# Segment attention in an audio tower: two 64x64 matmuls per tile in place of one with a block-diagonal operand

**Profiler page.** How to read it: one execution, slowest core, us unless ns; L and a number is a source line. 1 busy time by engine, 2 the same in 40 slices (tenths; PEclk the granted TensorE clock), 3 DMA queues, 4 the chain that set the end, 5 groups by cost and what they waited for, 6 DMA issues and landing times.

```text
span 49.6 us, 1123 instructions; the slowest of 8 cores (47.8 to 49.6 us)
## 1 busy us (share of the span) xinstructions
PE 42.9 (86%) x254; PEld 33.0 (67%) x254; DVE 32.1 (65%) x130; ACT 24.0 (48%) x67; POOL 14.9 (30%) x40
## 2 busy tenths in 40 slices
PE   0488993899999998999999999999999999599700
PEld 0213820599699885988999999989987974145300
DVE  0730082062679289999999959529978999657610
ACT  0000029466679368401989899793034009682200
POOL 1788400002907500570000520000520688760000
PEclk9999999999999999999999999999999999999955
DMA  0298799999500000000000000000000000000083
GB/s 0 45 199 100 183 307 218 249 310 290 132 9 0 13 7 0 7 0 0 0 0 0 0 0 0 0 0 0 13 0 7 0 0 7 0 0 0 33 317 125
DMA packets 2502, 3.19 MB, mean 64 GB/s; under 512 B 240, under 2 KB 1792, under 8 KB 2496
## 3 DMA queue, kind: packets, MB, share of 16 engines
q1 hardware_dynamic: 2464, 3.10, 23.1%
q0 software_dynamic: 32, 0.02, 0.9%
HBM read 2.53 MB, written 0.59 MB: 63 GB/s over the span
## 4 chain that ended last, share of the span: by engine, by line
PE 65%; issue 8%; DMA 7%; DVE 5%; ACT 4%; POOL 3%; SPq 1%; DVEq 0%; POOLq 0%; ACTq 0%
PE psum L872 13%; PE psum L813 9%; PE psum L854 7%; DMA x_ch<-x_ch_dram 7%; PE psum L777 5%; PE psum L919 5%; PE psum L889 4%; PE psum L938 3%; PE psum L785 3%; PE psum L897 3%; PE psum L907 3%; ACT L342 3%; PE psum L802 2%; PE psum L879 2%; PE psum L928 2%
## 5 line engine op out<-in xcount | busy, mean ns | idle before, releaser
L943 PE MATMUL psum<-warm 128*128 128x512 bf16 x20 | 6.8, 476 | 1.9 <-DVE warm L487 1.9
L872 PE MATMUL psum<-w_hi,yt 128*128 128x416 f32 x18 | 5.8, 377 | 0.2 <-DVE yt L554 0.2
L231 POOL TENSOR_TENSOR q_norm<-q_exp,q_rsum 128x288 f32<-128x288 f32 x2 | 1.9, 956 | 12.0 <-DVE q_rsum L577 12.0
L919 PE MATMUL psum<-mix,q_ch 97*128 97x224 f32 (+1 forms) x24 | 5.1, 356 | 0.0
L314 POOL TENSOR_TENSOR rstd<-var,minus_half 128x1 f32<-128x1 f32 x6 | 3.2, 544 | 5.5 <-DVE var L535 5.4
L813 PE MATMUL psum<-x_tok,seg_pt 128*128 128x193 f32 x12 | 4.8, 552 | 0.0
L342 ACT ACT_TABLE_LOAD x1 | 1.3, 1283 | 7.1 <-DVE seg_p L517 7.1
L943 PEld LDWEIGHTS psum<-warm 128*128 128x128 bf16 x20 | 2.0, 107 | 4.0 <-issue 2.7
L919 PEld LDWEIGHTS psum<-mix,q_ch 97*128 97x128 f32 (+1 forms) x24 | 4.3, 190 | 0.3 <-issue 0.3
L777 PEld LDWEIGHTS psum<-x_ch 96*64 96x64 f32 x48 | 3.0, 219 | 2.1 <-issue 2.1
L872 PE MATMUL psum<-w_lo,yt 128*128 128x416 f32 x12 | 4.3, 359 | 0.0
(11 more groups left out here) (101 smaller groups left out, 100.1 us busy)
## 6 DMA issues: line engine op xcount, KB each, us to landing
w_raw<-w_qkv_dram SPq DMA_DIRECT2D x2, 304.0 KB, 6.2
x_tok<-x_tok_dram SPq DMA_DIRECT2D x2, 288.0 KB, 6.5
rest_raw<-w_rest_dram SPq DMA_DIRECT2D x1, 304.0 KB, 7.2
x_ch<-x_ch_dram SPq DMA_DIRECT2D x1, 288.0 KB, 5.2
out<-result SPq DMA_DIRECT2D x1, 288.0 KB, 2.2
x_ch<-x_ch_dram SPq DMA_DIRECT2D x1, 192.0 KB, 3.3
out<-result SPq DMA_DIRECT2D x1, 192.0 KB, 1.9
wp_ext<-wp_t_dram SPq DMA_DIRECT2D x1, 168.0 KB, 6.6
```

The costliest lines, as they stand in the source:

```text
L231: return vec.tensor_tensor(by_head(q_norm[b][:, :, half_heads]), by_head(q_exp[b][:, :, half_heads]), q_rsum[b][:, :, g * GH:(g + 1) * GH] ...
L872: last = nc.tensor.matmul(qv_ps(b, t), yt[b][:, c, t * P:(t + 1) * P], w[:, a, 0:QVR], start=(i == 0), stop=(i == len(passes) - 1))
L919: last = nc.tensor.matmul(bank(OUT_BANKS[b][t])[:, 0:XD], q_ch[b][0:k, g, t * P:(t + 1) * P], mix[b][0:k, g, :], start=(g == 0), stop=(g = ...
L943: nc.tensor.matmul(bank(free_bank), warm[:, 0:P], warm[:, :], start=True, stop=True)
```

**Starting point.**

- median of 3 runs: 51.37 us (51.35 to 52.33)
- profiled execution, slowest core: span 49.6 us (47.8 to 49.6 us over the cores)
- TensorE (PE) busy: 42.9 us, 86% of the span
- TensorE weight loads (PEld) busy: 33.0 us, 67%
- VectorE (DVE), ScalarE (ACT), GpSimd (POOL) busy: 32.1, 24.0, 14.9 us
- segment probabilities times x (L813): 12 records, 4.8 us busy, 552 ns each
- L813 in the chain that ended last: 9% of the span
- GpSimd clears `seg_pt` (L269): 2 memsets of 423 ns, from 3.1 us
- granted clock of TensorE on this core: 1.00 from 4.9 to 22.6 us, mean 0.977

**Task.**

```python
def _L0_tok_ref(x):                       # x: (16, 750, 192), padded to 768 rows
    xs = x.reshape(B, -1, 128, D)[:, :, ::2, :]          # 6 segments of 64 kept tokens
    scores = jnp.einsum('bnqd,bnkd->bnqk', xs, xs) * scale
    attn = jax.nn.softmax(scores, axis=-1)
    out = jnp.einsum('bnqk,bnkd->bnqd', attn, xs)        # the product that the change touches
    return out.reshape(B, -1, D)

h = _L0_tok_ref(x)
h = h + _L0_attn_ref(_layernorm(h), Wq, bq, Wk, bk, Wv, bv, Wp, bp)   # linear attention, 12 heads
h = h + _L0_ffn_ref(_layernorm(h), weights_in, weights_out)           # a tree of small gated rows
```

**Modification.** The block-diagonal operand goes. `seg_pt` is 64 columns wide, with one segment's block on partitions 0 to 63 and the other's on 64 to 127. Each tile takes two matmuls, one for each half of the partitions, with outputs on the same half of the partitions of the same PSUM bank; the second of them signals. GpSimd's two memsets and the wait for them are gone. ScalarE's copies have the same sizes.

```diff
-        seg_pt = per_batch("seg_pt", [P, NT, P])
+        seg_pt = per_batch("seg_pt", [P, NT, SEGTOK])
...
-            for b in range(NB):
-                nc.gpsimd.memset(seg_pt[b][:, :, :], 0.0).then_inc(seg_pt_cleared, 1)
...
             def blocks(b):
-                act.wait_ge(seg_pt_cleared, b + 1)
                 act.wait_ge(seg_pt_done, b + 1)
                 for s in range(2):
-                    nc.scalar.activation(seg_pt[b][half(s), :, half(s)], seg_pt_ps(b)[:, :, half(s)], ACT.Copy).then_inc(seg_pt_copied, 1)
+                    nc.scalar.activation(seg_pt[b][half(s), :, :], seg_pt_ps(b)[:, :, half(s)], ACT.Copy).then_inc(seg_pt_copied, 1)
...
-                nc.tensor.matmul(bank(H_BANKS[b][t])[:, 0:D + 1], seg_pt[b][:, t, :], x_tok[b][:, t, :],
-                                 start=True, stop=True).then_inc(h_done, 1)
+                for s in range(2):
+                    last = nc.tensor.matmul(bank(H_BANKS[b][t])[half(s), 0:D + 1], seg_pt[b][half(s), t, :], x_tok[b][half(s), t, :],
+                                            start=True, stop=True)
+                last.then_inc(h_done, 1)
```

More of the change, by code:

```diff
@@ L184, in audio_tower_kernel @@
         ident_built, ident_cleared, ones_built, mask_built = sem("ident_built"), sem("ident_cleared"), sem("ones_built"), sem("mask_built")
-        mask_step, query_ones, seg_pt_cleared = sem("mask_step"), sem("query_ones"), sem("seg_pt_cleared")
+        mask_step, query_ones = sem("mask_step"), sem("query_ones")
         w_in_step, w_in_centred, router_transposed, router_ready = sem("w_in_step"), sem("w_in_centred"), sem("router_transposed"), sem("router_ready")
```

**Effect.** New time over old: 1.0128, so slower.

The changed kernel takes 52.44 us against 51.56 us in the same runs (medians of 20). The ratio is 1.0128, with a 95% interval of 1.0085 to 1.0171: about 0.66 us slower (0.0128 x 51.56), between 0.44 and 0.88.

What follows compares the result with a forecast made beforehand. TensorE was taken to bound the kernel where the change acts. A gain of about 0.4 us against up to 0.75 us lost, some hidden, was summed to +0.1 us (-0.4 to +0.8): 51.5 us, range 50.7 to 52.8.

Steps and rivals of the forecast that it cites:

- gain of 0.4 us: Segment matmuls on TensorE: smaller weight loads hide, a tile streams in about 2 x 322 ns, saving 2 x 32 ns per tile.
- loss of up to 0.75: TensorE, quarters between full-height work: about five changes of row grouping, up to 0.75 us together, some of it hidden.
- That the quarters run at once: Segment matmuls: quarters expected to overlap like the score matmuls' two array halves, which start 56 ns apart, not 107.
- The 55.5 us of serial quarters: Strongest slower case: quarters don't overlap, adding twelve 0.35 us passes on the path; slower by over 2% had chance 0.20.
- The loss of about 0.15 us at each change of row grouping: TensorE: some 0.15 us lost per change, read from 32-row router transpose passes starting 0.30 us before the first full-height pass.
- the five crossings forecast: TensorE: quarters between full-height work were to bring about five changes of row grouping, up to 0.75 us.
- That GpSimd's memsets and the narrower operand are off the path: GpSimd's 0.85 us of memsets and ScalarE's copies were claimed to be off the path.

**Why the prediction was right in its range and wrong in its sum.**

**The main cause.** The kernel became 0.66 us slower (ratio 1.0128, 1.0085 to 1.0171) because TensorE is the engine that bounds this stretch, and it loses time each time it goes from whole-array work to a group of part-array matmuls (pairs of 64x64 quarters that run at once) or back. The last quarter and the next transpose start 456 ns apart, where whole-array passes have 320; the next weight load, which otherwise runs under the matmul ahead of it, starts only there. The second item's tiles form two such groups, with transposes between them. From the first of these tiles to the last transpose of the first item the change adds 0.50 us. With the second item's three tiles put side by side, so that one group is gone, the quarters added 0.11 us, with as many pairs. Of the 0.47 us that the slowest core loses up to the projections, 0.18 are another thing, a longer pause between two semaphore waits, told below.

**The forecast** was 51.5 us, 50.7 to 52.8, from a gain of 0.4 us and a loss of up to 0.75, "some of it hidden". Measured were 52.44 us.

**That the quarters run at once** was the step that mattered most, and it held. It was read from the matmuls of the scores, which start 56 ns apart on average where their columns need 107 at the 1.2 GHz level. In the changed kernel the two quarters of a pair start 7 ns apart, or 34 in part of the second group, and the pairs 321 ns apart. The 55.5 us of serial quarters did not come. The Trainium skill, "TensorE: Matmul & The Clock Gate", Part 3, states that matmuls on different tiles of the array run concurrently, their starts about 4 ns apart; the trace agrees that they run at once, with 7 to 34 ns.

**The gain of 0.4 us** was the term that failed most. It took the mean distance of passes, 354 ns, as a pace held up by the 128-column load, and expected 322 with smaller loads. But the passes ran at 321 ns already, with the load hidden under them. The mean was raised by the first pass of each long group alone, 485 and 454 ns, with the load of the second behind it. With quarters these are 378 and 349 ns. So there is 0.1 us per long group to gain, two times and not twelve; the short third group, whose first distance went from 324 to 376 ns, lost 0.05.

**The loss of about 0.15 us at each change of row grouping** was right in size for one crossing, too narrow in kind and too high in number. A way out costs 0.14 us, and the load behind it another 0.05; a way in costs 0.14 (351 ns instead of 213). But with two matmuls of 128 rows x 64 columns per tile, which never change the row height, every distance of the stretch was the same as in the change (1.48, 0.27, 0.35, 0.84 us), and tiny matmuls of 64 and of 128 rows cost the same 0.44 us. A column split alone brings the price, and so does a row split alone: between 32-row matmuls and a transpose at the kernel's end it is 252 ns where a pass has 163. The size is partly luck: it was read from a gap of 0.30 us where 0.11 was needed, which is 0.19 and not 0.15. The Trainium skill, "TensorEngine Tiling (Array Packing)", Key Properties, says that "changing tiling mode (not just tile) drains the TensorE"; the gap of 456 ns at the end of the pairs fits that rule. Of the five crossings forecast, two count in full: the way out and the way in between the second item's second and third tile. The first way out coincides with a wait for exponentials (455 ns, and 428 before), the way in ahead of the second item's tiles is covered by the wait for ScalarE's copy, and behind the last way out the projection waits for VectorE in both kernels.

**A term that was missing:** 0.18 us in TensorE's sequencer, between the first two waits ahead of the second item's tiles (282 ns apart instead of 106). With quarters in the first item alone the kernel still had it, and took 0.3 us more (ratio 1.0060, 1.0011 to 1.0109). With as many more instructions but no pairs it had not, and took the same time (0.9998); nor had it with single tiny split matmuls. That the pairs bring it is shown; how is not.

**The sum.** On the slowest core from the first tile to the projections: -0.07 us in the first item's stretch, +0.21 ahead of the second item's, +0.06, +0.20 and +0.19 at the ways in and out, and -0.12 given back where the projection had waited for VectorE anyway: +0.47 us. Behind the first projection it is another 0.1 us (30.26 to 30.37). The span grew by 0.6 (49.6 to 50.2). The forecast was +0.1, and its own terms give +0.35 (0.75 less 0.4); that a quarter of a microsecond more would be hidden had no row behind it. So the range held because it allowed +0.8 for the boundaries and was drawn wider still, not because the sum was right: two terms were too large with opposite signs, and the one of 0.18 us was not in it. That GpSimd's memsets and the narrower operand are off the path held: with the memsets and the wide operand kept, and two matmuls of 128 rows x 64 columns per tile, TensorE had the distances of the change.

**Why the slowest core pays most.** Cores differ in when their matmuls go from the distances of the 1.2 GHz level to those of 2.4. On those that do so before the second item's tiles, the stretch from the transposes of exponentials to the projections grew from 4.70 to 4.86 us over the cores to 4.84 to 5.03, and a way out costs 0.09 us there (251 ns, and 163 before). On the late ones it grew from 5.67 to 6.20 us (core 5 of both). The slowest core was a late one in both profiles, and the slowest core is the time.

**What to carry to other kernels.**

Split the array where whole-array work would waste it, but count the groups of split matmuls: price each way in or out at about 0.14 us plus a late load at the 1.2 GHz level, and a way out at 0.09 at 2.4, against what the smaller loads and passes save. Put all split matmuls of a stage side by side where the order allows; here it didn't, as that order alone took 53.12 us against 51.82 (ratio 1.0265). A zero-padded block-diagonal operand is no waste when its passes stream the same number of columns; here it ran at the same pace as the two quarters and needed no switch. Do not take a mean distance for a pace: look at whether every pass has it or only the first.

**What the hardware showed beyond that.**

- A transpose with a 64-column operand behind one with 128 columns pays nothing: 17.04 to 17.25 in the kernel before, 0.21 us, as for the next ones. Of the matmuls with 64 columns only those that are no transposes paid.
- A tiny matmul of 8 columns costs 0.44 us when it stands between whole-array fp32 passes in its own 64 columns, more than a pass of 193 columns.
- The granted clock of core 5 reads 1.00 from 6.1 to 7.5 us, where 512-column fillers start 427 ns apart, and 1.00 from 40.5 to 42.5 us, where they start 215 apart. The distances tell the level; the column does not.
